# The second layer's gathered rows: scaled, split in two and summed in fp32r with one-hots as weights, and 16 more groups in sheets

## The chip, the cores and the metric

The kernel runs on one core of a Trainium2 chip. The time is that of one execution on the device, in microseconds (us); several runs give a median. TensorE (PE in the rows) does the matmuls, and its weight loads are listed apart as PEld. VectorE is DVE, ScalarE is ACT, GpSimd is POOL, and SyncE (SP) only issues DMAs here. SBUF is the on-chip memory, PSUM the one that TensorE writes.

## What is computed

`x` is 12500 x 256, with 200000 edges `src -> dst`, sorted by `dst`, with weights. One graph block and one expert block follow each other, both with a residual. The helpers for normalizing are left out here.

```
def hconv(x, src, dst, ew, w1, b1, w2, b2, g, b):
    h   = relu(x @ w1 + b1)
    msg = ew[:, None] * h[src]
    agg = segment_sum(msg, dst, num_segments=N)
    return relu(bn(agg @ w2 + b2, g, b))
x  = x0 + relu(bn(hconv(relu(bn(hconv(xn, ...))), ...)) + xn)     # xn = layernorm(x0)
x  = x + sum over 8 experts of softmax gate * three dense layers of layernorm(x)
```

The two calls of `hconv` are the two layers. The destination of edge number i grows about as the square of i / 200000, so the first groups of edges touch few nodes, and many edges go to each.

## The kernel before

The program is five blocks in a row: `first_layer` (layer norm, `x @ w1`, and the tables of the edges), `aggregate(0)`, `second_layer`, `aggregate(1)`, and, after the last norms, `experts`. Each block lists the instructions of every engine in order by hand; semaphores tie the engines. The change touches the tables in `first_layer` and the whole of `aggregate(1)`; `aggregate(0)` keeps its program.

**Edges.** 128 edges are a tile, 4 tiles a group (`GT`), 391 groups in all (`NG`). `src_col`, `rel_col` and `ew_col` hold for each tile a column with the source, the destination relative to the group's first one, and the weight. `FGL` says how many groups at the front are not gathered: 120 in layer 1 and 128 in layer 2. These are the hot groups, in **sheets**.

**Gathered groups.** For each of the other groups (271 and 263, `NQL`), numbered q:
- GpSimd issues four indirect DMAs (L1015, `gather`), each bringing 128 rows of `h` into one of 16 buffers `G` (they are called wst, f_xr and f_u in the rows). The first gather of group q waits for `g_mm` of group q-4.
- VectorE makes four one-hots of the relative destination (`onehots`, L1253), and multiplies them by the edge's weight (`weigh`, L1259). Both run two groups ahead (`AG` = 2), and `weigh` of q+2 stands behind the sum of q in VectorE's list.
- TensorE multiplies in fp32 the gathered rows, as weights, with the one-hots (L1099): for each half of the 256 channels four matmuls of 128 columns, each of them two records in the trace. The last one counts `g_mm`. The result has the channels on the partitions, as `agg` has them.
- VectorE adds it to the window of `agg` (L1379), and counts `g_add`.

**Sheets.** A sheet holds, for `count` segments of the node axis, `w` columns for each of the 98 blocks of 128 source nodes. It is a weight matrix. For each tile of a hot group TensorE makes a product (L1053, `hot_products`) from two one-hots, and VectorE adds it into the sheet (`hot_add`, L1297), in a place read from a register. ScalarE clears the cells of a segment (L1143), prepares the lower one-hots (`lows`, L1160 to L1167) and stores the finished segment. Then, for each sheet and each of the 98 blocks, a **unit** (L1067) multiplies in fp32 the block of `h` with its columns of the sheet, and the sum over the blocks stays in PSUM bank pF. Batches of four blocks are loaded by SyncE (`load`). `seg_add` (L1313) puts the segments into `agg`. Layer 2 uses the four sheets that layer 1 made, and one of its own.

**Chunks.** `agg` has 25 chunks of 512 nodes. When one is complete, ScalarE (`split`, L1213) and VectorE (L1322) split it in an upper and a lower half in fp32r, TensorE multiplies by `w2` (L1076), ScalarE copies back (L1220) and stores `z`, and VectorE takes statistics (L1329).

**Order.** `hot_q`, `unit_at`, `seg_at` and `order_q` are lists, worked out when the program is built from costs written by hand, that say behind which group q each hot tile, unit, segment and chunk stands, on every engine alike. In layer 2 the hot tiles stand behind groups 0 to 20 (`HOT_Q`), and the units end before group 243 (`UNITS_END`).

Of the kernel before, what the change touches and what calls it, by code (L numbers as in the profile page):

```python
def build(nc, a, out):
# [8 lines left out]
    P = 128  # L10
# [4 lines left out]
    TPC = 4  # L15
# [7 lines left out]
    GW = GB * P  # L23
    NB = -(-N // P)
# [7 lines left out]
              (48, [(4, 2, 7)])]  # L32


    MADE = [[3, 2, 1, 0], [4]]
    USED = [[3, 2, 1, 0], [3, 2, 1, 0, 4]]
# [13 lines left out]
    FG = FGL[1]  # L50
    seg_of = [k for k, (n, w, win) in enumerate(SEGS) for _ in range(n)]
# [13 lines left out]
    assert FG <= min(P, NG) and FGL[0] % 4 == 0 and FG % 4 == 0 and NB % 2 == 0 and NB // 2 * W_WIN <= CH  # L65
# [61 lines left out]
    FRONT_C = [3, 3]  # L127
# [14 lines left out]
    with top:  # L142
# [25 lines left out]
        xr = sb(top, "f_xr", [P, TPC, C])  # L168
        u = sb(top, "f_u", [P, KC, CH])
# [17 lines left out]
        src_col = sb(edges, "src_col", [P, GT * GW], i32)  # L187
        rel_col = sb(edges, "rel_col", [P, GT * GW])
        ew_col = sb(edges, "ew_col", [P, GT * GW])
# [18 lines left out]
        def first_layer():  # L208
            with ExitStack() as s:
                def in_agg(i, dt=fp32):  # L210
# [6 lines left out]
                col_row, rel_row, past_row, key_row, high_row, low_row = (agg[0:FG, 1, i * GE:(i + 1) * GE] for i in range(6))  # L217
                high_i = agg[0:FG, 1, 6 * GE:7 * GE].bitcast(i32)
                least_row, most_row, base_r, under_row, over_row = (agg[0:1, 1, i * GE:i * GE + GW] for i in range(7, 12))
                least = sb(s, "least", [1, 8])  # L220
                past_c = sb(s, "past_c", [P, 1])
# [4 lines left out]
                seg_row = sb(s, "seg_row", [1, P])  # L226
                last_row, win_row = sb(s, "last_row", [1, P]), sb(s, "win_row", [1, P])
                seg_c, shift_c = sb(s, "seg_c", [P, 3]), sb(s, "shift_c", [P, 1])
                tile_min, window_f = sb(s, "tile_min", [P, GT]), sb(s, "window_f", [P, GT])
                window_i = sb(s, "window_i", [P, GT], i32)  # L230
# [10 lines left out]
                H = [xr] + [sb(s, f"a_h{i}", [P, TPC, C]) for i in range(2)]  # L241
# [30 lines left out]
                         for lo in range(0, GB, per) for what in ("src", "ew", "dst")] + [("front", [0, 1])]  # L272
# [16 lines left out]
                with nc.Block() as block:  # L289
# [24 lines left out]
                    def _(g):  # L314
# [15 lines left out]
                        if FG < P:  # L330
                            g.memset(last_row[:, FG:P], 0.0)
                            g.memset(win_row[:, FG:P], 0.0)
# [46 lines left out]
                    def _(g):  # L379
# [5 lines left out]
                        for i in range(NCH + 4):  # L385
# [32 lines left out]
                            if i == I_BASE:  # L418
                                g.wait_ge(idx, WINDOW_I)
                                g.dma_start(window_dram, window_i[0:FG, :]).then_inc(window_st, 16)  # L420
# [5 lines left out]
                            if I_TURN <= i < I_TURN + NT:  # L426
                                what, bs = turns[i - I_TURN]
                                dstbuf = {"src": src_col, "ew": ew_col, "dst": rel_col, "front": None}[what]
                                g.wait_ge(side_p, TURNS + i - I_TURN + 1)
                                for n, gb in enumerate(bs):  # L430
                                    if what == "front":
                                        ins = g.activation(
                                            (key_col, low_col)[n][:, :].rearrange("p (j f) -> p j f", f=FG),
                                            pT[(i - 1) % 2][:, n * GE:(n + 1) * GE].rearrange("p (j f) -> p j f", f=P)[:, :, 0:FG],
                                            ACT.Copy)
                                        continue
# [6 lines left out]
                    def _(g):  # L443
                        for n in ("src", "dst", "ew"):
                            g.memset(raw[n][:, GB - 1, :], 0).then_inc(clear, 1)
                        for i in range(NCH + 4):
# [64 lines left out]
                            if i == I_REL:  # L511
# [15 lines left out]
                                if FG < P:  # L527
                                    g.tensor_copy(seg_row[:, FG:P], base_f[0:1, FG:P])
# [82 lines left out]
                    def _(g):  # L611
                        g.wait_ge(init, 2)
                        for i in range(NCH + 4):
# [61 lines left out]
                            if I_TURN <= i < I_TURN + NT:  # L675
# [5 lines left out]
                                if what == "front":  # L681
                                    g.wait_ge(idx, KEY)
# [1573 lines left out]
```

## Time and profile before

| what | us |
| --- | --- |
| median of 3 runs | 5287.32 (5284.51 to 5297.65) |
| the profiled execution, its own time | 5268.64 |
| its span, first to last instruction | 5266.8 |
| first gather of layer 2 starts | 1913.1 |
| block `aggregate(1)`, about | 1903 to 3461 |
| experts, about | 3530 to 5267 |

In the span TensorE is busy 4618.8 us (88%), VectorE 2545.1, ScalarE 2204.8 and GpSimd 2211.6. One slice of the page is 131.7 us, and a digit is the busy share of that slice in tenths. A row of windows gives the stretch, its length, and then for each engine the busy time and, in brackets, the number of instructions; the last three figures are the granted clock of TensorE as a share of full speed (1.00 is 2.4 GHz, 0.5 is 1.2 GHz), the busy share of the DMA engines, and GB/s. In a row of the timeline, the start and duration in us stand first, and in brackets how long the engine had been idle and what ended that; "issue" is time in which it waited for nothing that the profile shows, and "remote" a signal that the profile can't put down to an instruction. Durations overlap where matmuls are pipelined.

### The profile page before, as it was taken

The numbers are of one execution on the slowest core, as the hardware profiler recorded it, in microseconds if no ns is written. First come the engines' busy times: TensorE is split into PE (matmuls) and PEld (weight loads), VectorE is DVE, ScalarE is ACT, GpSimd is POOL, SyncE is SP. The second block draws the span as 40 slices with busy tenths as digits, with TensorE's granted clock in tenths as the row PEclk, the third lists the DMA queues.
The fourth block names the chain that finished last, engine by engine and source line by source line (L and its number), as shares of the span: only waits on it lengthen the run. The fifth ranks groups of instructions, "written<-read, shape, count | busy, mean of one in ns | idle before, by whom it ended". The sixth has DMA issues, their size and how long they took to land. (4 is left out here: it accounts for less than half of the span.)

```text
span 5266.8 us, 69886 instructions
## 1 busy us (share of the span) xinstructions
PE 4618.8 (88%) x25525; PEld 3797.5 (72%) x25525; DVE 2545.1 (48%) x5624; ACT 2204.8 (42%) x3514; POOL 2211.6 (42%) x2341
## 2 busy tenths in 40 slices
PE   7678998988899589888888888649999999999999
PEld 6666666777666476567775557638888888888888
DVE  7556566666333553111112122256666666666665
ACT  5544444544111352000000000057777777777777
POOL 1566666666666466666666666640000000000000
PEclk9889999999999799989999999869999999999999
DMA  5567775778755157556665556531111111111110
GB/s 169 154 187 252 254 254 186 244 235 277 232 210 197 51 200 250 191 188 219 206 224 196 198 201 217 160 100 29 29 33 33 33 33 25 30 28 33 33 28 15
DMA packets 591461, 767.86 MB, mean 146 GB/s; under 512 B 150928, under 2 KB 484219, under 8 KB 584718
## 3 DMA queue, kind: packets, MB, share of 16 engines
q1 hardware_dynamic: 328176, 378.73, 21.5%
q0 software_dynamic: 104016, 282.36, 17.0%
q10 hardware_dynamic: 158926, 102.28, 6.5%
q8 instruction: 206, 3.38, 0.3%
q14 instruction: 137, 1.12, 0.1%
HBM read 610.69 MB, written 139.88 MB: 143 GB/s over the span
## 5 line engine op out<-in xcount | busy, mean ns | idle before, releaser
L1067 PE MATMUL pf<-work 128*128 128x484 f32 (+4 forms) x3528 | 1231.9, 484 | 91.0 <-issue 48.6
L1015 POOL DMA_INDIRECT wst<-h,src_col x1072 | 1052.2, 981 | 520.2 <-issue 290.0
L1067 PEld LDWEIGHTS pf<-work 128*128 128x128 f32 x3528 | 651.9, 197 | 400.5 <-issue 304.2
L2059 DVE TENSOR_TENSOR f_hl<-f_hf,f_hh 128x1024 fp32r<-128x1024 f32 (+1 forms) x400 | 479.9, 1200 | 637.6 <-ACT f_hf L1922 637.4
L1213 ACT ACTIVATE ah<-agg 128x1024 fp32r<-128x1024 f32 (+1 forms) x50 | 51.8, 1037 | 1671.7 <-DVE agg L1379 1129.4
L1915 ACT ACTIVATE f_hh<-f_p,f_sh,f_sc 128x512 fp32r<-128x512 f32 (+1 forms) x800 | 571.7, 768 | 397.8 <-PE f_p L2157 396.4
L1099 PEld LDWEIGHTS ps<-oh,wst 128*128 128x128 f32 x4288 | 561.8, 204 | 164.0 <-issue 101.7
L1099 PE MATMUL ps<-oh,wst 128*128 128x128 f32 x4288 | 580.4, 289 | 98.0 <-issue 40.9
L1015 POOL DMA_INDIRECT f_xr<-h,src_col x534 | 522.4, 978 | 256.8 <-issue 144.9
L1015 POOL DMA_INDIRECT f_u<-h,src_col x528 | 516.0, 977 | 270.3 <-issue 141.3
L1379 DVE TENSOR_TENSOR agg<-agg,ps 128x64 f32 (+27 forms) x374 | 98.2, 263 | 1017.7 <-remote 622.5
L1922 ACT ACTIVATE f_hf<-f_p,f_sh,f_sc 128x512 f32<-128x512 f32 (+1 forms) x800 | 572.4, 775 | 0.0
L1297 DVE TENSOR_TENSOR agg<-agg,px 128x686 f32 (+4 forms) x512 | 352.7, 689 | 187.2 <-PE px L1053 79.2
L1379 DVE TENSOR_TENSOR agg<-agg,px 128x140 f32 (+24 forms) x160 | 45.3, 283 | 696.8 <-remote 487.3
L2071 DVE SCALAR_TENSOR_TENSOR f_x<-f_p,f_gate,f_x 128x256 f32<-128x256 f32 x784 | 324.5, 476 | 2.4 <-PE f_p L2212 2.4
L2212 PE MATMUL f_p<-Wo_hi,f_hh 128*128 128x256 f32 (+1 forms) x1568 | 317.7, 284 | 2.1 <-DVE f_x L2071 2.1
L2212 PE MATMUL f_p<-Wo_lo,f_hh 128*128 128x256 f32 (+1 forms) x1568 | 314.4, 282 | 0.0
L2212 PE MATMUL f_p<-Wo_hi,f_hl 128*128 128x256 f32 (+1 forms) x1568 | 314.2, 282 | 0.0
L2212 PEld LDWEIGHTS f_p<-Wo_hi,f_hh 128*128 128x128 f32 (+1 forms) x1568 | 250.7, 189 | 25.9 <-issue 11.0
L2157 PE MATMUL f_p<-f_hh,W_hi 128*128 128x512 f32 (+1 forms) x800 | 252.9, 397 | 1.2 <-ACT f_hf L1922 1.2
L2157 PE MATMUL f_p<-f_yh,W_hi 128*128 128x512 f32 (+1 forms) x800 | 248.5, 392 | 4.3 <-DVE f_yl L2010 2.4
L2157 PE MATMUL f_p<-f_yl,W_hi 128*128 128x512 f32 (+1 forms) x800 | 247.3, 390 | 0.0
(281 smaller groups left out, 7590.0 us busy)
## 6 DMA issues: line engine op xcount, KB each, us to landing
work<-h SPq DMA_DIRECT2D x216, 512.0 KB
work<-front SPq DMA_DIRECT2D x50, 1024.0 KB
work<-front SPq DMA_DIRECT2D x50, 968.0 KB
front<-agg ACTq DMA_DIRECT2D x24, 1600.0 KB
work<-front SPq DMA_DIRECT2D x50, 576.0 KB
work<-front SPq DMA_DIRECT2D x50, 512.0 KB
front<-agg ACTq DMA_DIRECT2D x11, 2200.0 KB
wst<-h,src_col POOLq DMA_INDIRECT x1072
```

Source lines behind the costliest of these rows:

```text
L1015: g.indirect_dma_start(G[t % R], None, h_dram[layer], bass.IndirectOffsetOnAxis(ap=src_col[:, col:col + 1], axis=0)).then_inc(ga[t % R], 16)
L1067: ins = g.matmul(pF[:, k, 0:count * w].rearrange("p (s c) -> p s c", c=w), HB[a % 2][0:r, n, k * P:(k + 1) * P], x, start=b == 0, stop=b = ...
L1099: ins = g.matmul(pS[bank_of[q]][:, k, :], G[t % R][:, k * P:(k + 1) * P], OH[t % RO], start=t == tiles_of[q][0], stop=t == tiles_of[q][-1])
L1213: g.activation(AH[n % 2][:, :, 0:nn], agg[:, :, c * CH:c * CH + nn], ACT.Copy).then_inc(z_hi, 1)
L1297: g.tensor_tensor(v, v, x, ALU.add).then_inc(hot_a, 1)
L1379: g.tensor_tensor(win, win, pS[bank_of[q]][:, :, 0:wide], ALU.add).then_inc(g_add, 1)
L1915: ins = g.activation(hhi[l][q % 2][:, m, 0:nn], p[:, m, 0:nn], ACT.Relu, bias=shift[l][:, col], scale=scale[l][:, col])
L1922: ins = g.activation(hf[l][:, m, 0:nn], p[:, m, 0:nn], ACT.Relu, bias=shift[l][:, col], scale=scale[l][:, col])
L2059: g.tensor_tensor(hlo[l][q % 2][:, :, 0:nn], hf[l][:, :, 0:nn], hhi[l][q % 2][:, :, 0:nn].bitcast(fp32), ALU.subtract).then_inc(f_lo[l], 1)
L2071: ins = g.scalar_tensor_tensor(X1[0:r, j, :], p3[0:r, j, :], gate[c % 2][0:r, j, e:e + 1], X1[0:r, j, :], ALU.mult, ALU.add)
L2157: ins = g.matmul(o[:, m, 0:nn], ww[:, k, m * P:(m + 1) * P], xx[:, k, 0:nn], start=i == 0 and k == 0, stop=i == 2 and k == KC - 1)
L2212: ins = g.matmul(p3[0:r, j, :], x[:, k, j * P:j * P + r], w[:, k, :], start=n == 0 and k == 0, stop=n == 2 and k == KC - 1)
```

## The change

- **More groups in sheets.** Sheet 4 gets eight segments in place of four, with windows of 8; a sheet 5 of four segments of 56 columns is new. `FGL` becomes 120 and 144. Layer 2 has 24 hot groups of its own (96 tiles) in place of 8 (32 tiles), and gathers 247 groups in place of 263. Since 144 is more than 128, the tables of the front are made in two blocks (`FB`) in `first_layer`. The columns of the tables are `TW` = 392 apart in place of 512.
- **The sums of layer 2.** ScalarE multiplies each gathered tile by its edges' weights and rounds it to fp32r (`upper_half`); VectorE makes the rest (`lower_half`), in fp32r too. TensorE takes the bare one-hots as weights and both halves as the moving data (`half_sums`): 8 matmuls of 256 columns, into one bank `pN`, with the destinations on the partitions. ScalarE copies that to SBUF (`take_sums`), TensorE turns it in two transposes (`turn_sums`), one group later, into the bank `pT`, and VectorE adds it to `agg` in the next iteration (`add_sums`). `weigh` and the clearing of the one-hots fall away.
- **Buffers.** In layer 2 the ring `G` has 12 buffers in place of 16, and the gathers wait for `g_lo` (VectorE's halves of group q-3) in place of `g_mm`. One-hots and halves have room for two groups. `xr` and `u`, which were gather buffers too, move to the experts' part of SBUF.
- **ScalarE's list.** In layer 2 the clears, `lows`, stores, zeroing (now in four parts) and chunk splits are set between the groups' copies by q (`halved_program`); before, they stood one after the other.
- **Order.** `HOT_Q` of layer 2 goes from 20 to 60, with a start at 6, `ZERO_Q` from 25 to 72, `FRONT_C` from 3 to 4, and a group counts 1100 in place of 1776 in the plan of the units. Products of chunks stand a group later.

```diff
-              (48, [(4, 2, 7)])]
-    MADE = [[3, 2, 1, 0], [4]]
-    USED = [[3, 2, 1, 0], [3, 2, 1, 0, 4]]
+              (48, [(8, 2, 8)]),
+              (56, [(4, 2, 8)])]
+    MADE = [[3, 2, 1, 0], [4, 5]]
+    USED = [[3, 2, 1, 0], [3, 2, 1, 0, 4, 5]]
...
-    HOT_Q = [194, 20]
-    ZERO_Q = [q + 5 for q in HOT_Q]
+    HOT_Q = [194, 60]
+    HOT_START = [0, 6]
+    ZERO_Q = [HOT_Q[0] + 5, HOT_Q[1] + 12]
...
-        R, RO = 16, 12
+        RING, RO = [16, 12], 12
...
                             if t % GT == 0 and t >= R:
-                                g.wait_ge(g_mm, E0 + t // GT - RG + 1)
+                                if layer == 0:
+                                    g.wait_ge(g_mm, E0 + t // GT - RG + 1)
+                                else:
+                                    g.wait_ge(g_lo, t // GT - RG + 1)
...
+                        def half_sums(q):
+                            wide = width(FGL[layer] + q)
+                            g.wait_ge(g_oh, E0 + q + 1)
+                            g.wait_ge(g_lo, q + 1)
+                            if q >= 1:
+                                g.wait_ge(g_out, q)
+                            for t in tiles_of[q]:
+                                onehot = OH_all[:, t % (HALF_G * GT), 0:wide]
+                                for n, x in enumerate((GH[t % (HALF_G * GT)], GL[t % (HALF_G * GT)])):
+                                    ins = g.matmul(pN[0:wide, :], onehot, x, start=t == tiles_of[q][0] and n == 0,
+                                                   stop=t == tiles_of[q][-1] and n == 1)
+                            ins.then_inc(g_mm, 1)
+
+                        def turn_sums(q):
+                            wide = width(FGL[layer] + q)
+                            g.wait_ge(g_out, q + 1)
+                            if q >= 1:
+                                g.wait_ge(g_add, E0 + q)
+                            for k in range(KC):
+                                ins = g.transpose(pT[:, k, 0:wide], sums[0:wide, k * P:(k + 1) * P], ident[0:wide, 0:wide])
+                            ins.then_inc(g_turn, 1)
+
+                        for q in range(NQ):
+                            if halved:
+                                if q >= 1:
+                                    turn_sums(q - 1)
+                                half_sums(q)
+                            else:
+                                whole_sums(q)
...
+                        def upper_half(q):
+                            for t in tiles_of[q]:
+                                e = F0[layer] + t
+                                col = e % GT * TW + e // GT
+                                g.wait_ge(ga[t % R], gathered_value(layer, t))
+                                if q >= HALF_G:
+                                    g.wait_ge(g_mm, E0 + q - HALF_G + 1)
+                                g.activation(GH[t % (HALF_G * GT)], G[t % R], ACT.Copy, scale=ew_col[:, col:col + 1]).then_inc(g_hi, 1)
+
+                        def take_sums(q):
+                            wide = width(FGL[layer] + q)
+                            g.wait_ge(g_mm, E0 + q + 1)
+                            if q >= 1:
+                                g.wait_ge(g_turn, q)
+                            g.activation(sums[0:wide, :], pN[0:wide, :], ACT.Copy).then_inc(g_out, 1)
...
+                            for q in range(HALF_G):
+                                upper_half(q)
+                            n_split = 0
+                            for q in range(NQ):
+                                take_sums(q)
...
+                                if q + HALF_G < NQ:
+                                    upper_half(q + HALF_G)
+                                while n_split < NCH and split_at[n_split] <= q:
+                                    split(n_split)
+                                    if n_split >= 1:
+                                        keep(n_split - 1)
+                                    n_split += 1
...
+                        def lower_half(q):
+                            for t in tiles_of[q]:
+                                e = F0[layer] + t
+                                col = e % GT * TW + e // GT
+                                g.wait_ge(g_hi, t + 1)
+                                ins = g.scalar_tensor_tensor(GL[t % (HALF_G * GT)], G[t % R], ew_col[:, col:col + 1],
+                                                             GH[t % (HALF_G * GT)].bitcast(fp32), ALU.mult, ALU.subtract)
+                            ins.then_inc(g_lo, 1)
```

On VectorE, iteration q of layer 2 is now: `add_sums(q - 1)`, `onehots(q + 2)`, the hot rows and adds of q, `lower_half(q + 2)`, the segments and the chunks.

## Rows read from the trace of the kernel before

**Rows 1.** The page, 40 slices of the span: TensorE's busy tenths.
```profile
PE   7678998988899589888888888649999999999999
```
**Rows 2.** Windows: two of layer 1's edges, two of layer 2's.
```profile
800.00:1300.00 500.00, 441.98 (x2552) 374.14 (x2551) 316.53 (x823) 240.76 (x575) 323.83 (x328) 0.97 0.73 236
1400.00:1750.00 350.00, 329.83 (x1581) 227.47 (x1580) 115.98 (x263) 39.96 (x41) 243.62 (x242) 0.99 0.56 189
2000.00:3300.00 1300.00, 1105.24 (x5594) 837.27 (x5592) 259.00 (x794) 53.18 (x55) 860.97 (x894) 0.92 0.62 208
3300.00:3440.00 140.00, 92.76 (x573) 86.56 (x574) 41.01 (x93) 11.93 (x12) 93.79 (x96) 0.85 0.49 155
```
**Rows 3.** Timeline, 3367 to 3383 us: one late signal and who waits.
```profile
3367.57 1.95 PE L1099 MATMUL ps<-oh,wst 128*128 128x128 f32 x16
...
3369.41 0.95 POOL L1015 DMA_INDIRECT f_xr<-h,src_col  x1 [0.30 <-issue]
...
3381.99 0.32 DVE L1379 TENSOR_TENSOR agg<-agg,ps 128x160 f32 x1 [10.17 <-remote]
3382.13 0.94 POOL L1015 DMA_INDIRECT wst<-h,src_col  x1 [2.98 <-remote]
```
**Rows 4.** Waits, 1950 to 3440 us: total us, times, longest.
```profile
DVE agg L1379 <- remote: 782.8, 121, 11.7
...
POOL wst L1015 <- remote: 90.1, 39, 3.0
...
POOL f_xr L1015 <- remote: 49.3, 24, 3.2
POOL f_u L1015 <- remote: 48.2, 22, 3.3
PE px L1099 <- issue: 48.0, 71, 3.4
...
PE ps L1099 <- issue: 37.8, 46, 3.4
```
**Rows 5.** Windows, TensorE alone, layer 2: L1099, L1067, L1053, in this order.
```profile
1900.00:3460.00 1560.00, 585.47 (x4204) 0.92 0.61 203
...
1900.00:3460.00 1560.00, 664.60 (x1960) 0.92 0.61 203
...
1900.00:3460.00 1560.00, 32.95 (x128) 0.92 0.61 203
```
**Rows 6.** Timeline of TensorE in the experts, fp32r matmuls of 256 columns.
```profile
4004.75 0.40 PE L2212 MATMUL f_p<-Wo_hi,f_hh 128*128 128x256 f32 x2
4004.99 0.40 PE L2212 MATMUL f_p<-Wo_lo,f_hh 128*128 128x256 f32 x2
```
**Rows 7.** Groups by form, experts: a transpose (busy us, mean ns).
```profile
L2117 PE MATMUL f_pm<-ident,f_y 128*128 128x128 f32 x194 | 26.2, 279 | 9.7 <-DVE f_y L2003 9.7
```
**Rows 8.** Groups by form, layer 2: unit records of three widths.
```profile
L1067 PE MATMUL pf<-work 128*128 128x484 f32 x388 | 178.2, 591 | 7.9 <-issue 6.4 <-DMA work<-front 1.2
...
L1067 PE MATMUL pf<-work 128*128 128x256 f32 x388 | 103.1, 406 | 26.7 <-DMA work<-front 14.7 <-issue 11.4
L1067 PE MATMUL pf<-work 128*128 128x192 f32 x388 | 76.0, 347 | 20.6 <-DMA work<-front 16.0 <-issue 4.7
```
**Rows 9.** Groups by form, whole span: the nearest operations on ScalarE and VectorE.
```profile
L1143 ACT ACTIVATE agg<-zero_col 128x4800 f32<-128x4800 f32 x4 | 16.8, 4192 | 3.5 <-PEq L1533 3.5
...
L401 ACT ACTIVATE a_y<-a_x,ln 128x256 f32<-128x256 f32 x73 | 31.5, 497 | 0.0
...
L1297 DVE TENSOR_TENSOR agg<-agg,px 128x686 f32 x180 | 154.8, 860 | 69.3 <-remote 30.7 <-PE px L1053 21.7 <-issue 14.2
L1268 DVE TENSOR_SCALAR hw<-agg,key_col 128x687 fp32r<-128x687 f32 x119 | 67.7, 569 | 0.0
...
L1969 DVE SCALAR_TENSOR_TENSOR f_x<-f_x,ln,wst 128x256 f32<-128x256 f32 x93 | 39.0, 481 | 3.7 <-DMA wst<-wst 1.5
```
**Rows 10.** Source L1015: the gathers, ns min, median, max.
```profile
L1015 POOL DMA_INDIRECT wst<-h,src_col x1072: 943/949/2242, 167.1 to 3437.7; - x179
```

More of the change, by code:

```diff
@@ L23, in build @@
     GW = GB * P
+    TW = NG + NG % 2
     NB = -(-N // P)
@@ L50, in build @@
     FG = FGL[1]
+    FB = -(-FG // P)
+    FR = [min(P, FG - b * P) for b in range(FB)]
     seg_of = [k for k, (n, w, win) in enumerate(SEGS) for _ in range(n)]
@@ L271, in first_layer @@
                 turns = [(what, list(range(lo, min(lo + per, GB))))
[L272 removed]
+                         for lo in range(0, GB, per) for what in ("src", "ew", "dst")] + [("front", [b]) for b in range(FB)]
                 NT = len(turns)
@@ L662, in _ @@
                                 g.wait_ge(idx, MIN)
+                                for b in range(1, FB):
+                                    g.transpose(side[0:1, b * P:(b + 1) * P], group_min[:, b:b + 1], ident[:, :])
                                 g.transpose(side[0:GB, 0:P], group_min[:, :], ident[:, :]).then_inc(side_p, 1)
@@ L702, in build @@
         NQL = [NG - f for f in FGL]
-        ga = [sem(f"g_ga{i}") for i in range(R)]
+        ga = [sem(f"g_ga{i}") for i in range(RING[0])]
         g_eq, g_oh, g_mm, g_add = sem("g_eq"), sem("g_oh"), sem("g_mm"), sem("g_add")
         oh_set = sem("oh_set")
+        g_hi, g_lo, g_out, g_turn = sem("g_hi"), sem("g_lo"), sem("g_out"), sem("g_turn")
         batch_in = [sem(f"batch_in{i}") for i in range(2)]
@@ L759, in build @@
             cost = [363 + 153 * hot(layer, t)[4] for t in range(NHOT[layer])]
-            hot_q.append([sum(cost[:t]) * HOT_Q[layer] // sum(cost) for t in range(NHOT[layer])])
+            start = HOT_START[layer]
+            hot_q.append([start + sum(cost[:t]) * (HOT_Q[layer] - start) // sum(cost) for t in range(NHOT[layer])])
         def hot_behind(layer, q):
@@ L790, in build @@
             cost = [4 * (3 + SHEET[i][0] * SHEET[i][1] // 6 * 5) for i in USED[layer] for b in range(NB)]
-            other = [16 * 111 + sum(max(224, NB * hot(layer, t)[4] * 9 // 10) for t in hot_behind(layer, q))
+            other = [(16 * 111, 1100)[layer] + sum(max(224, NB * hot(layer, t)[4] * 9 // 10) for t in hot_behind(layer, q))
                      + (560 if q > ZERO_Q[layer] else 0) for q in range(NQL[layer])]
@@ L1365, in _ @@
                             win = agg[:, :, bass.ds(base, wide)]
-                            g.wait_ge(g_mm, E0 + q + 1)
+                            if halved:
+                                g.wait_ge(g_turn, q + 1)
+                            else:
+                                g.wait_ge(g_mm, E0 + q + 1)
                             if q >= 1:
                                 g.wait_ge(g_add, E0 + q)
-                            if q >= 1 and (added := sum(len(adds_behind(layer, x)) for x in range(q))):
+                            if added := sum(len(adds_behind(layer, x)) for x in range(after)):
                                 g.wait_ge(f_add, S0 + added)
```

376 lines of the change are left out of this document (242 added, 134 removed).

## Prediction

> **What bounds the kernel now.** I read first the page's slices, to place the stages. The second layer's edge stage runs in slices 15 to 26 and the change lives there; the experts behind it are a flat band of TensorE work that no line of the diff shortens [rows 1]. Then the windows, which give the pace. Edges come in groups of four gathers. In 2000:3300 there are 894 gathers, so 1300 / 894 = 1.454 us for one and 5.82 us for a group. In 3300:3440, where the sheets are finished, TensorE's busy share falls from 85% to 66%, and the pace is 140 / 96 x 4 = 5.83 us. In the first layer behind its hot tiles (1400:1750) it is 5.79, and with hot tiles in it (800:1300) 6.10 [rows 2]. So the pace does not follow the matrix work.
>
> GpSimd alone would do a group in 5.02 us: a gather takes 0.95 us and the next starts 0.30 us later [rows 3]. The missing 0.8 us a group are waits at the ring of 16 buffers: 90.1 + 49.3 + 48.2 = 187.6 us before its gathers, over 1490 us, put down to a remote signal [rows 4]. What they wait for is seen in the timeline [rows 3]. The matmuls of one group end at 3369.52 (3367.57 and 1.95). Its sum on VectorE starts at 3381.99, after 10.17 us of idle time, and the gather four groups on at 3382.13: the signal g_mm came some 12 us after the end that the trace has for the matmuls. VectorE's sums sat 782.8 us "remote" in 121 such waits [rows 4]. So TensorE, VectorE and GpSimd are tied in one loop by g_mm, which comes late. TensorE may run two groups ahead of what VectorE has seen (weigh of q stands behind the sum of q-2), the ring four.
>
> **The change, part by part.** (1) *Groups.* FGL[1] goes from 128 to 144, so the second layer has 247 groups in place of 263 and 987 gathers in place of 1051. 64 x 1.454 = 93 us less, if the pace stays.
>
> (2) *TensorE's sums.* Before, a group is 16 records of 128 columns; 4204 records take 585 us [rows 5]. After, it is 8 matmuls of 256 columns in fp32r and two transposes. The nearest row is the experts' L2212, fp32r at 256 columns: starts 0.24 us apart for two, so 0.12 each [rows 6]. With breaks I take 0.13: 1974 x 0.13 = 257 us. The transposes are 494; the experts' cost 26.2 / 194 = 0.135 us each in a run of eight [rows 7]; I take 0.16, as here two stand alone: 80 us. Gain 585 - 337 = 248 us of TensorE.
>
> (3) *Sheets.* Sheet 4 goes from 192 to 384 columns, a sixth sheet of 224 comes. A block is four records. 192 columns cost 76.0 / 388 = 0.196 us a record, 256 cost 0.266, 484 cost 0.459 [rows 8]; on lines between these 384 cost 0.37 and 224 cost 0.23. So 98 blocks x 4 x (0.174 + 0.23) = 158 us more. Hot tiles go from 32 to 96, four matmuls each, at 0.26 us a record (32.95 us for 128 [rows 5]): 96 x 4 x 0.28 - 33 = 75 us more. TensorE's sum is -248 + 158 + 75 = -15 us: nearly nothing.
>
> (4) *ScalarE*, idle in this stage (53 of 1300 us [rows 2]), gets five copies a group. 128x256 from SBUF is 31.5 / 73 = 0.43 us, 0.50 alone [rows 9]; one from PSUM I take as 0.5. That is 2.3 us a group, hidden by the 5.8 us pace. *VectorE* loses weigh, which I count at nothing, and gets four scaled differences, 39.0 / 93 = 0.42 us each [rows 9], 1.7 us a group, hidden too: it is busy 20% of 2000:3300 [rows 2].
>
> (5) *Hot tiles crowd.* 96 tiles now stand in groups 6 to 60, 1.78 a group. Each costs VectorE a row (0.57 us at 687 columns) and an add (0.86 at 686), by width 0.65 and 0.97 at 784 [rows 9]: 1.78 x 1.62 = 2.9 us, and with 1.7 for the differences and some 0.5 for one-hot and sum 5.1 us. ScalarE has 12 clears of 5600 columns, 4.9 us each by the 4.19 us at 4800 [rows 9], between copies that TensorE waits for; before, nothing there was urgent. The nearest row is the first layer's hot stretch, 6.10 us a group at 63% VectorE. I take 6.2 for 54 groups: 54 x 0.4 = +22 us; ends 0 and 90 us.
>
> (6) *The new waits.* turn_sums of q-1 waits for g_out, that is for ScalarE's copy, that is for g_mm of q-1; behind it in TensorE's queue stand half_sums of q, hot products, units and chunk products, and for g_mm of q wait ScalarE, VectorE and, through g_lo, GpSimd. TensorE may thus lead by one group, where it had two. The cover is the units between half_sums and the turn: (664.6 + 158) / 227 = 3.6 us a group. A signal up to 3 us late is hidden, a later one shows. On the other side GpSimd's release comes from g_lo of group G-3, which needs g_mm of G-5 and some 3 us of halves, where it was g_mm of G-4: with groups of 5 us, 2 us more room. I set the two against each other and keep the pace; ends -0.65 and +0.5 us a group.
>
> (7) *Small.* TensorE idled 48.0 + 37.8 = 86 us before the sums' matmuls with nothing to wait for ("issue" [rows 4]). These records fall from 4204 to 1974 + 494 = 2468; if the gaps fall with them it is -35 us, if they are cover anyway 0; I take -10. Layer 1 has two more blocks of keys and one more step to prepare: +5 us, ends 0 and 15. The loads get 25 batches and wider sheets, by shape some 34 MB; 208 GB/s [rows 2] become some 230, and 800:1300 ran at 236 with a DMA share of 0.73 [rows 2], so I count nothing for it.
>
> The sum: -93 + 22 - 10 + 5 = -76 us. The profiled execution took 5268.6 us (span 5266.8), so 5193; the median of the runs is 5287.3, 18.7 us above it. I predict 5211, say **5210 us**.
>
> **A rule of the skill against the change.** The gathers' row shows 949 ns in the median and 2242 at most [rows 10]. From 2000:3300 to 800:1300 VectorE's share goes from 20% to 63%, much of it in sums with an input in SBUF or two, and the mean gather from 860.97 / 894 = 0.963 us to 323.83 / 328 = 0.987 [rows 2]. The Trainium skill, SBUF — State Buffer, "Who interferes with whom", says that a VectorE instruction with two SBUF inputs contends with a GpSimd one that reads SBUF, and that the loser blocks for the whole instruction. By that rule each difference could hold a gather for its 0.42 us; by the means it costs 0.02 us. The trace agrees in the direction, hardly in the size. I keep the means.
>
> **Rivals.**
> *A, the forecast:* same pace, fewer groups, 5210; ends 5150 and 5265 by the ends of (5) and (7). Chance 0.42.
> *B, lockstep:* TensorE's one-group lead meets the late signals. Half_sums plus turn are 1.4 us, units 3.6, and if a third of the signals come some 6 us late, (6 - 3) / 3 = 1 us a group shows, with 0.3 for clock and gaps 6.3 us. (6.3 - 5.82) x 247 = 119 us more than A: 5329. It turns slower above 5.82 + 76 / 247 = 6.13 us a group. For it: the 12 us of [rows 3]. Against: in 800:1300, with more work on TensorE, VectorE waits less. Chance 0.25; this is the case of the other sign.
> *C, the ring gets free:* the signals come sooner when TensorE is asked for less at a time, and GpSimd paces at 5.02 and contention, 5.17 us: 0.65 x 247 = 160 us less, 5050. Chance 0.18.
> *D, the crowd of (5) binds:* 7.5 us a group there, 54 x 1.3 = 70 us more than A, 5280: no change. Chance 0.10.
> *E, gathers blocked by VectorE:* each gather held by one difference, 0.95 + 0.42 + 0.30 = 1.67 us, 987 x 1.67 = 1648 us against 1436 (987 x 1.454), so 212 more than A, 5422. Against: 949 ns is the median now, with two such instructions a group. Chance 0.05. The Trainium skill's rule above, in its hard form, would give this case.
>
> **Range and chances.** Leaving out E and the far tails of B and C, the range is 5050 to 5365. Within 0.3% (16 us, about what this kernel's three runs can tell) counts as the same: 5271 to 5303. Faster: A nearly whole, C, a little of B and D: 0.65. Same: 0.09. Slower: most of B, E, and part of D: 0.26.
>
> **What would show it.** GpSimd's count in a 1300 us window: 894 if A, 1000 or more if C, 830 or less if B. Groups: 247 sums at the add's line, 987 gathers. The copies of 128x256 on ScalarE at 0.4 to 0.5 us and the differences at 0.42. For B, TensorE's idle time before the transposes, released by ScalarE, of 100 us and more. For D, clears and hot adds in the chain of the first 60 groups. For E, a gather's median above 1.1 us. Wrong altogether if TensorE's fp32r sums cost much more than 0.13 us, or if the late signals have to do with what I don't see here.

## The result: slower by 2.2%

The changed kernel takes 5410.3 us in the median (5389.4 to 5421.2), the kernel before 5288.2 in the same comparison. The ratio is 1.0224 (95% interval 1.0207 to 1.0241). The forecast of 5210 us missed by 200 us and had the wrong sign; 5410 lies above the range as well. The profiled execution took 5400.9 us (span 5399.0) against 5268.6 before, 132 us more.

The windows place the loss. After the name of the window stand its length, then the busy time and count of PE, PEld, DVE, ACT and POOL, then the granted clock, the DMA share and GB/s:

```profile
800.00:1300.00 500.00, 444.31 (x2550) 374.35 (x2549) 316.93 (x826) 239.00 (x564) 326.24 (x329) 0.97 0.74 235
1400.00:1750.00 350.00, 330.85 (x1558) 225.48 (x1557) 110.98 (x254) 38.48 (x39) 241.79 (x241) 0.98 0.56 189
2000.00:3300.00 1300.00, 1059.17 (x4413) 700.76 (x4412) 635.17 (x1485) 539.64 (x1225) 767.72 (x786) 0.90 0.69 230
3300.00:3440.00 140.00, 110.36 (x585) 99.92 (x583) 55.98 (x130) 44.85 (x106) 82.11 (x84) 0.93 0.75 244
```

Layer 1's two windows answer to [rows 2] within one gather. In 2000:3300 there are 786 gathers where there were 894: one in 1.654 us where it was 1.454, so 6.62 us a group in place of 5.82. Over the whole layer, 987 gathers take 1630.5 us, 1051 took 1528.8. The sum over the span: 64 gathers fewer, -93; the others 0.197 us slower each, +195; layer 1 starts 8 us later, the turn between the layers takes 8 more, the stretch behind the last gather 14 more. That is 132 us. Nearly all of the surprise is in the pace.

TensorE's busy time alone, line by line, in layer 2: the sums' matmuls, the turns, the sheets, the hot products:

```profile
1900.00:3600.00 1700.00, 320.02 (x1974) 248.37 (x1974) 0.88 0.65 217
...
1900.00:3600.00 1700.00, 84.82 (x494) 58.20 (x494) 0.88 0.65 217
...
1900.00:3600.00 1700.00, 812.72 (x2352) 458.34 (x2352) 0.88 0.65 217
...
1900.00:3600.00 1700.00, 106.91 (x384) 72.19 (x384) 0.88 0.65 217
```

Together 1324.5 us against 1283.0 for the sums, sheets and hot products in [rows 5]: 41 us more, and TensorE still has idle time. The engines that got new work are far from full (VectorE 635 and ScalarE 540 of 1300 us). So the reason isn't a full engine. The waits, 2000 to 3300 us (total us, times, longest):

```profile
ACT sums L1292 <- remote: 385.0, 56, 12.2
ACT sums L1292 <- PE ps L1164: 240.4, 86, 8.8
DVE agg L1556 <- remote: 191.3, 30, 11.0
POOL wst L1067 <- DVE gl L1420: 181.8, 50, 6.1
...
POOL rows L1067 <- DVE gl L1420: 128.5, 35, 9.9
PEld ps L1174 <- ACT sums L1292: 126.7, 35, 11.0
```

ScalarE waits for g_mm, VectorE for g_turn, GpSimd 310 us for the differences, TensorE before its turns for ScalarE's copy. "remote" is the late signal of [rows 3] again. One such case in the timeline (start, duration, engine, line):

```profile
2702.32 0.28 PE L1164 MATMUL ps<-gl,oh 128*54 128x256 f32 x1
...
2706.50 0.38 ACT L1292 ACTIVATE sums<-ps 54x256 f32<-54x256 f32 x1 [4.87 <-remote]
2706.50 0.39 DVE L1412 TENSOR_TENSOR oh<-lane,rel_col 128x224 fp32r<-128x224 f32 x1 [2.48 <-remote]
...
2706.93 0.33 PE L1174 MATMUL ps<-ident,sums 54*128 54x54 f32 x2 [1.55 <-ACT sums L1292]
```

The sums end at 2702.60. Both engines that wait for g_mm start at 2706.50, 3.9 us later, and only then TensorE's turn.

### The profile page after: what moved, and what is told of

Same layout as the page of the kernel before. It is cut to its first block and busy times, and to the rows that moved or that the text cites. A ratio compares the mean times of both kernels' runs of the same rounds, so it can differ in the third digit from the quotient of the medians.

```text
span 5399.0 us, 71671 instructions
## 1 busy us (share of the span) xinstructions
PE 4642.1 (86%) x24452; PEld 3705.7 (69%) x24452; DVE 2990.8 (55%) x6475; ACT 2776.6 (51%) x4904; POOL 2159.2 (40%) x2281
## 3 DMA queue, kind: packets, MB, share of 16 engines
q0 software_dynamic: 100944, 273.96, 16.3%
## 5 line engine op out<-in xcount | busy, mean ns | idle before, releaser
L1119 PE MATMUL pf<-work 128*128 128x484 f32 (+5 forms) x3920 | 1381.1, 491 | 122.9 <-DMA work<-front 101.1
L1067 POOL DMA_INDIRECT wst<-h,src_col x1203 | 1183.7, 984 | 697.7 <-issue 332.7
L1067 POOL DMA_INDIRECT rows<-h,src_col x867 | 854.0, 985 | 504.8 <-issue 233.5
L1465 DVE TENSOR_TENSOR agg<-agg,px 128x686 f32 (+5 forms) x576 | 417.8, 725 | 193.1 <-remote 82.2
L1412 DVE TENSOR_TENSOR oh<-lane,rel_col 128x144 f32<-128x144 f32 (+52 forms) x518 | 200.5, 387 | 214.2 <-remote 145.5
L1420 DVE SCALAR_TENSOR_TENSOR gl<-wst,ew_col,gh 128x256 fp32r<-128x256 f32 x659 | 277.3, 482 | 72.5 <-ACT gh L1285 52.5
L1151 PEld LDWEIGHTS ps<-oh,wst 128*128 128x128 f32 x2176 | 286.6, 206 | 41.7 <-issue 17.9
L1151 PE MATMUL ps<-oh,wst 128*128 128x128 f32 x2176 | 293.0, 291 | 18.9 <-DVE oh L1427 13.7
L1164 PE MATMUL ps<-gh,oh 128*36 128x256 f32 (+25 forms) x987 | 284.8, 316 | 18.8 <-DVE gl L1420 18.3
L1285 ACT ACTIVATE gh<-wst,ew_col 128x256 fp32r<-128x256 f32 x659 | 279.9, 496 | 16.3 <-DMA wst<-h,src_col 15.4
L1164 PE MATMUL ps<-gl,oh 128*36 128x256 f32 (+25 forms) x987 | 274.4, 305 | 1.4 <-issue 1.4
```

The source lines that it names most:

```text
L1067: g.indirect_dma_start(G[t % R], None, h_dram[layer], bass.IndirectOffsetOnAxis(ap=src_col[:, col:col + 1], axis=0)).then_inc(ga[t % R], 16)
L1119: ins = g.matmul(pF[:, k, 0:count * w].rearrange("p (s c) -> p s c", c=w), HB[a % 2][0:r, n, k * P:(k + 1) * P], x, start=b == 0, stop=b = ...
L1151: ins = g.matmul(pS[bank_of[q]][:, k, :], G[t % R][:, k * P:(k + 1) * P], OH[t % RO], start=t == tiles_of[q][0], stop=t == tiles_of[q][-1])
L1164: ins = g.matmul(pN[0:wide, :], onehot, x, start=t == tiles_of[q][0] and n == 0, stop=t == tiles_of[q][-1] and n == 1)
L1285: g.activation(GH[t % (HALF_G * GT)], G[t % R], ACT.Copy, scale=ew_col[:, col:col + 1]).then_inc(g_hi, 1)
L1465: g.tensor_tensor(v, v, x, ALU.add).then_inc(hot_a, 1)
```

## The experiments

Each run was compared with the kernel before on its own chip, whose median went from 5284 to 5335 us; so compare the ratios, not the times. The paces carry this difference of the chips too, up to 0.9%. "Late" is the time from the end that the trace has for the last matmul that signals to the increment in the semaphore records, over layer 2; the pace is that of layer 2, first to last gather. Records are missing for some increments, so the means are over some 190 to 260 of them. Where TensorE may be two groups ahead (the old sums, and e3, e5, e13, e14) an increment can belong to the group before, so there the real delays are longer. e4, e8 and e16 leave out the choice of the gathered rows.

| kernel | ratio to before | pace, us a group | g_mm late, mean (most), us |
|---|---|---|---|
| before | 1 | 5.82 | 2.86 (11.9) |
| changed | 1.0224 (1.0207 to 1.0241) | 6.61 | 1.76 (10.6), g_turn 1.24 |
| e1 six sheets, old sums | 0.9926 (0.9910 to 0.9943) | 6.12 | 1.63 (7.5) |
| e2 new sums, old sheets | 1.0285 (1.0264 to 1.0305) | 6.52 | 2.90 (14.3) |
| e3 second banks | 1.0207 (1.0187 to 1.0228) | 6.65 | 1.88 (12.4) |
| e5 e2 and second banks | 1.0248 (1.0217 to 1.0279) | 6.36 | 3.32 (15.3) |
| e6 bf16 halves | 1.0241 (1.0210 to 1.0272) | 6.59 | 1.92 (12.3) |
| e7 e6, deeper | 1.0248 (1.0218 to 1.0278) | 6.67 | 2.09 (21.4) |
| e13 e7 and second banks | 1.0210 (1.0193 to 1.0227) | 6.50 | 2.01 (16.8) |
| e9 fills of 128 | 1.0089 (1.0060 to 1.0118) | 6.33 | 1.57 (13.7) |
| e10 landed every third group | 1.0140 (1.0115 to 1.0164) | 6.47 | 1.21 (9.0) |
| e14 e13 and fills of 128 | 1.0094 (1.0071 to 1.0118) | 6.26 | 1.74 (19.8) |
| e15 fills of 256 | **0.9966** (0.9949 to 0.9983) | 6.08 | **0.03 (1.1)** |
| e11 e1 and fills of 128 | 0.9901 (0.9885 to 0.9918) | 6.03 | 1.59 (14.2) |
| e17 e1 and fills of 256 | **0.9894** (0.9877 to 0.9911) | 5.99 | 0.13 (2.5) |
| e18 e17, both layers | 0.9938 (0.9921 to 0.9954) | 5.99 | 0.30 (4.9) |
| e12 before and fills of 128 | 1.0006 (0.9993 to 1.0020) | 5.84 | 2.70 (14.3) |
| e4 changed, plain loads | 0.969 (one run) | 5.54 | 0.01 (0.0) |
| e8 before, plain loads | 0.932 (one run) | 4.52 | 0.01 (0.0) |
| e16 e1, plain loads | 0.974 (one run) | 5.56 | 0.01 (0.0) |

**One part at a time.** e1 takes the old sums back, e2 the old sheets.

```diff
-                halved = layer == 1
+                halved = False          # e1, with RING = [16, 16] and HOT_START = [0, 0]
-              (48, [(8, 2, 8)]),
-              (56, [(4, 2, 8)])]
+              (48, [(4, 2, 7)])]        # e2, with MADE and USED without sheet 5, HOT_Q = [194, 26]
```

> Groups and sheets of the change alone: 144 groups in sheets, six sheets, 96 hot tiles, but layer 2's sums as they were before (f32, weighed one-hots, 16 matmuls of 128 columns, ring of 16). Theory L (the new sums tie TensorE one group ahead of ScalarE's copy, and signals that come late show each time): the pace returns to 5.8 to 5.9 us a group, 247 groups, so 60 to 90 us under before, 5200 to 5230. Theory H (what binds is the chain copy, halves, differences between one group's signal and the next sums and the ring): the same, 5200 to 5230. Theory S (the wider sheets, their loads and the crowded hot tiles set the pace): it stays at 6.3 to 6.6 us a group, 5330 to 5400.

> The sums of the change alone: halves, fp32r sums and turns in layer 2, ring of 12, with the old sheets (128 groups, 263 groups gathered, 32 hot tiles, in groups 6 to 26). Theories L and H: pace 6.3 to 6.6 us a group over 263 groups, 130 to 200 us above before, 5420 to 5490. Theory S: 5.8 us a group, 5280 to 5310.

Fewer groups and more sheets together give -0.7%. That is less than the 60 to 90 us expected: the pace is 6.12 and not 5.8 to 5.9, so the sheets with the old sums cost a group some 0.25 to 0.3 us. The new sums cost 2.9% with the old sheets (e2) and 3.0% on top of the new ones (changed against e1), so theory S falls as the main cause. In 2000:3300 of e2 TensorE is less busy than in any other run:

```profile
2000.00:3300.00 1300.00, 919.11 (x3744) 605.43 (x3742) 529.42 (x1328) 458.13 (x1090) 772.83 (x799) 0.84 0.57 187
```

**Giving the lead back.** This was the mechanism of rival B.

```diff
-                pN, pT = banks[0][:, 0:C], pS[1]
+                pair_of = [0 if q <= hot_q[layer][-1] else q % 2 for q in range(NQL[layer])]
+                pN, pT = [banks[2 * i][:, 0:C] for i in range(2)], [pS[2 * i + 1] for i in range(2)]
...
-                                if q >= 1:
-                                    turn_sums(q - 1)
+                                if q >= 2:
+                                    turn_sums(q - 2)
```

> The changed kernel with a second bank for the sums, a second one for the turned sums and a second copy in SBUF, used in turn behind group 60 (before it the hot tiles hold these banks), and the turn of q-2 in place of q-1 ahead of the sums of q. TensorE may run two groups ahead again. Theory L: pace behind group 60 falls from 6.5 to 5.8 to 6.0 us, and the first 60 stay at 6.8: 187 x 0.5 = 95 us less, 5300 to 5330. Theory H: the halves of q+2 still stand behind the copy of q on ScalarE, so under 25 us less, 5385 to 5410. Theory S: no change, 5400 to 5415.

> The sums of the change with the old sheets (as e2_half128, 1.0285 of before), and with the second banks, second copy and later turn of e3_two_banks, in use behind group 26. In e2 TensorE is busy 68% and waits 164 of 600 us before the turns. Theory L (one bank for the sums keeps TensorE in step with ScalarE's copy): these waits go, the pace falls from 6.5 to 5.9 us over 237 groups, 140 us less: 1.000 to 1.008 of before. Theory H (halves of q+2 stand behind the copy of q, and the ring behind them): the wait moves to the sums and the gathers, pace 6.3 or more, 1.022 to 1.029.

e3 gives 0.2% and e5 0.4% over e2, where about 2% was expected; both lie inside the intervals. TensorE's waits before the turns do go: 67 of 600 us (2550 to 3150) in the changed kernel, 19 in e3. But something else takes their place. In e5 it can be seen:

```profile
2771.41 0.28 PE L1170 MATMUL ps<-gl,oh 128*54 128x256 f32 x1
...
2775.83 0.39 PE L1131 MATMUL px<-ah,hw 128*128 128x512 f32 x1
...
2776.49 0.40 PE L1131 MATMUL px<-ah,hw 128*128 128x512 f32 x1 [0.27 <-issue]
2776.67 0.95 POOL L1070 DMA_INDIRECT wst<-h,src_col  x1 [0.30 <-issue]
2777.19 0.19 PEld L1131 LDWEIGHTS px<-ah,hw 128*128 128x128 f32 x1 [1.17 <-issue]
...
2777.89 0.39 PE L1131 MATMUL px<-ah,hw 128*128 128x512 f32 x1 [1.00 <-issue]
2777.92 0.95 POOL L1070 DMA_INDIRECT wst<-h,src_col  x1 [0.30 <-issue]
...
2780.43 0.95 POOL L1070 DMA_INDIRECT wst<-h,src_col  x1 [0.30 <-issue]
...
2784.27 0.38 ACT L1299 ACTIVATE sums<-ps 54x256 f32<-54x256 f32 x1 [10.35 <-remote]
```

The sums end at 2771.69; the increment is recorded at 2784.25, 12.6 us later, and ScalarE starts at 2784.27. GpSimd's gathers follow each other at 1.25 us up to the one at 2780.43. Meanwhile TensorE, which could run on, starts one instruction every 0.70 us (2776.49, 2777.19, 2777.89), with no wait that the profile shows. So TensorE itself is held, not only the engines that wait for it. In 2000:3300 such starts, 0.69 to 0.71 us apart, number 132 in the kernel before, 114 in e12, 100 in e5, 49 in e13, 36 in e3 and 18 in e1, but 7 in the changed kernel, which stands waiting for ScalarE's copy instead. They number 4 in e15 and 0 to 2 with plain loads, both below. So with second banks and a longer lead part of one kind of idle time turns into the other. The Trainium skill, Perfetto Trace Analysis, "Optimizing Tensor Performance", advises to rotate independent sums through PSUM banks; e3 and e5 did that, and it was worth 0.2 and 0.4% here: the waits for the copy out of the bank went, and the held starts came in their place.

**More depth.** Halves in bf16 take half the room; e7 spends it on depth. (The sums of layer 2 are less precise in e6, e7, e13 and e14.)

```diff
-                    GH_all = sb(s, f"gh{layer}", [P, HALF_G * GT, C], f32r)
+                    GH_all = sb(s, f"gh{layer}", [P, HALF_G * GT, C], bf16)   # e6; GL_all, OH_all too
-        RING, RO = [16, 12], 12
+        RING, RO = [16, 16], 12          # e7, with HALF_G = 3
```

> The changed kernel with both halves and the one-hots kept in bf16 in place of f32r (less precise sums in layer 2, same instructions, same depths): a control for the next run. Both theories: within 0.4% of the changed kernel, 1.018 to 1.026 of before.

> As e6_bf16_control, but the room that bf16 frees is given to depth: halves and one-hots of three groups in place of two, and a ring of 16 gathers in place of 12. Still one bank for the sums. Theory H: pace from 6.6 to 6.0 us a group, 150 us less than the control, 0.992 to 1.000 of before. Theory L: under 40 us less, 1.014 to 1.022.

> e7_bf16_deeper (halves of three groups, ring of 16, in bf16) with the second banks and later turn of e3_two_banks: both couplings loosened at once. Lockstep theory (one-group lead and the halves' depth bind in turn): pace behind group 60 falls from 6.4 to 5.9 us, 90 to 120 us less than e7, 1.002 to 1.010 of before. Theory G (TensorE's signals are held up while gathers run back to back; depth makes the runs longer): within 40 us of e7, 1.016 to 1.028.

e7 is no better than its control, and bank and depth together (e13) are 0.3% under e6, within the intervals. Theories L and H fall as the main cause: some 15 us of 150 hang on them, as far as these runs can tell.

**No indirect gathers.** The same buffers, the same waits, the same queue and number of packets (100944 on the software queue in both), but GpSimd issues plain transfers of 128 adjoining rows.

```diff
-                            g.indirect_dma_start(G[t % R], None, h_dram[layer], ...).then_inc(ga[t % R], 16)
+                            lo = t * 37 % (N // P - 1) * P
+                            g.dma_start(G[t % R], h_dram[layer][lo:lo + P, :]).then_inc(ga[t % R], 16)   # layer 2 only
```

> The changed kernel, but in layer 2 each gather is a plain DMA of 128 rows that lie together, issued by GpSimd into the same buffer (leaves out the choice of rows). If the late signals of TensorE come with the indirect gathers, they are gone in layer 2 (median and mean under 0.1 us between the end of a group's matmuls and the copy of its sums) and the pace is set by TensorE's own work at some 4.5 us a group: 500 us less, about 4900. If they belong to the sheets' matmuls or to the profile, they stay at a mean of some 2 us, and the pace at 6 us or above: 5250 to 5400.

> The kernel before with layer 2's gathers as plain DMAs of 128 rows that lie together (leaves out the choice of rows). In e4 this took the late signals away. If they are what held the old form at 5.82 us a group, it falls to TensorE's own 5.0 us a group or under: 200 to 250 us less than before on the same chip. If 5.82 was set by GpSimd and DMA alone: 50 us or less.

> e1_whole144 with layer 2's gathers as plain DMAs (leaves out the choice of rows). With nothing held up, e8 (128 groups, old sums) ran at 4.5 us a group and e4 (the change) at 5.5. If the wider sheets and the crowd of hot tiles set the difference: 5.2 to 5.5 here. If the new sums and their waits do: 4.7 to 4.9 (TensorE's work of 822 us in place of 665).

No signal of TensorE in layer 2 is late any more. The same measure of lateness reads 0.01 us here, so it isn't made by the ends that the trace gives the matmuls. The paces were not those expected: e4 came to 5.54 us a group and 5168 us where 4.5 and 4900 were expected, e8 to 4.52 and 360 us less than before where 200 to 250 were. A plain load also takes GpSimd 0.53 us in place of 0.95, so not all of the gain is the signals'. And the order of the three kernels turns round: with nothing held up the six sheets cost 4% (e16 against e8), and the new sums nothing or less (e4 0.969, e16 0.974; one run each, on different chips). What a part of the change is worth depends on whether the gathers hold TensorE. My pace for e16 (4.7 to 4.9 by the sums, 5.2 to 5.5 by the sheets) came out on the sheets' side, 5.56.

**Room between the gathers.** In the changed kernel the late signals come where GpSimd has issued many gathers in a row. Of its 29 signals (g_mm, g_turn) over 6 us late in 2000:3300, 97% arrive in a pause of GpSimd, with 10 gathers back to back before; those under 0.3 us late have 4 before them. In the first layer's hot stretch, where GpSimd pauses every 4 or 5 gathers, none is over 6 us late. That alone doesn't show which causes which, as GpSimd also pauses when a late signal keeps the ring from coming free. So the next runs give GpSimd useless work.

```diff
+                            if layer == 1:
+                                if t:
+                                    g.wait_ge(paused, t)
+                                g.memset(b1_next[:, 0:128], 0.0).then_inc(paused, 1)     # e9; 0:256 in e15
```

> The changed kernel, with a fill of 128 columns of an unused buffer on GpSimd behind each of layer 2's gathers, some 0.2 us, so that gathers no longer follow each other at 1.25 us but at some 1.45 to 1.5. Theory G (a run of gathers back to back holds up TensorE's signals until GpSimd pauses; depth only makes the runs longer): the signals of 6 us and more go, the mean delay falls from 1.8 to under 0.7 us, and the pace from 6.6 to 6.0 us a group: 0.995 to 1.007 of before. If the delays have another cause, the fills add to the 6.6 us: 1.03 or more of before.

> The changed kernel, with GpSimd waiting in layer 2 after every third group until that group's rows have landed: one pause of some 2.3 us in 12 gathers. Theory G: the ring of 12 already ends its runs there, so delays and pace stay about as they are, 6.5 to 6.8 us a group: 1.018 to 1.032 of before. If only the mean rate of gathers mattered, it would do as much as the fills of e9.

> e1_whole144 (144 groups in sheets, the old sums, ring of 16) with the fills of e9. Theory G: the delays shrink here too, pace from 6.1 to 5.9 us: 0.980 to 0.990 of before, where e1 stood at 0.9926. Otherwise 1.00 or more.

> The kernel before with the fills of e9. Its pace is 5.82 us a group with 15% of the time in pauses of GpSimd. Theory G: a gather every 1.45 us is 5.8 a group with no pause needed, so no slower and perhaps a little faster: 0.99 to 1.003. Otherwise the fills add 0.2 us to each gather, up to 0.8 us a group or 200 us: 1.02 to 1.04.

> e13_banks_and_depth with fills of 128 columns behind the gathers as in e9. Theory G: 60 to 90 us less than e13, and with the loop loosened a pace of 6.0 us: 0.995 to 1.006 of before. If spacing and depth are two ways to the same gain: no less than the better of e9 (1.0089) and e13.

> e9_spread with fills of 256 columns, some 0.12 us longer each: a gather every 1.7 us, 6.8 a group by itself if it were never held. Theory G: the delays shrink further, but GpSimd's own pace is now above 6.3: 6.8 to 6.9 us a group, 1.03 to 1.035 of before; mean delay under 1.0 us. If 256 columns cost GpSimd less than 0.35 us, 1.01 to 1.02.

Work added to GpSimd makes the changed kernel faster: 1.3% with fills of 128 columns, 2.6% with fills of 256, which take it just below the kernel before (0.3%). The groups by form on GpSimd in 2000:3300, e9 and then e15 (count, busy us, mean ns, idle before):

```profile
L1068 POOL DMA_INDIRECT wst<-h,src_col x548 | 544.4, 993 | 200.3 <-DVE gl L1425 113.1 <-issue 87.2
L1068 POOL DMA_INDIRECT rows<-h,src_col x276 | 275.1, 997 | 95.9 <-DVE gl L1425 50.6 <-issue 45.3
L1073 POOL MEMSET b_next<- 128x128 f32 x823 | 188.0, 228 | 0.4
```

```profile
L1068 POOL DMA_INDIRECT wst<-h,src_col x569 | 574.0, 1009 | 101.2 <-issue 92.8 <-DVE gl L1425 8.5
L1068 POOL DMA_INDIRECT rows<-h,src_col x285 | 289.4, 1015 | 50.5 <-issue 47.1 <-DVE gl L1425 3.5
L1073 POOL MEMSET b_next<- 128x256 f32 x854 | 288.2, 337 | 0.5
```

GpSimd does 854 gathers and 854 fills in the time in which it did 786 gathers before, and its waits for the differences fall from 310 us to 12. And the waits of e15 have no "remote" among the largest: 

```profile
DVE gl L1425 <- ACT gh L1290: 307.2, 226, 5.6
ACT gh L1290 <- DMA wst<-h,src_col: 244.8, 153, 4.3
ACT sums L1297 <- PE ps L1169: 209.0, 86, 9.4
```

ScalarE now waits for gathers to land, and GpSimd has almost no idle time left but that between issues: the gathers set the pace. The timeline of e15 shows the regular beat and a prompt signal:

```profile
2700.00 0.95 POOL L1068 DMA_INDIRECT wst<-h,src_col  x1 [0.16 <-issue]
...
2700.95 0.33 POOL L1073 MEMSET b_next<- 128x256 f32 x1
...
2701.45 0.95 POOL L1068 DMA_INDIRECT wst<-h,src_col  x1 [0.17 <-issue]
...
2703.17 0.42 PE L1169 MATMUL ps<-gl,oh 128*58 128x256 f32 x1
...
2703.63 0.38 ACT L1297 ACTIVATE sums<-ps 58x256 f32<-58x256 f32 x1 [0.23 <-PE ps L1169]
```

A gather starts every 1.45 us at the closest; in e9 every 1.34, and there signals are still 1.57 us late in the mean. The step from late to prompt lies between these two. The distance of the gathers and the length of the fill change together here, and no run spaces the gathers by idle time alone. My own expectations missed in part: for e9 I had asked for a mean under 0.7 us and a ratio of 1.007 at most; for e15 I took the fill 0.25 us too long and expected a loss; e11 (6.03 us a group for 5.9) and e14 (1.0094 for 1.006 at most) gained less than expected. e10, whose waits for landed rows come to 2.6 us in 12 gathers, was to change nothing and gave 0.8%, less than the fills of e9, though its signals are less late in the mean (1.21 us against 1.57). So the mean alone doesn't give the time. e14 shows that depth adds nothing to the fills (1.0094 against 1.0089). e12 leaves the kernel before where it was, and its signals as late (2.70 us).

> e1_whole144 (144 groups in sheets, old sums) with fills of 256 columns behind layer 2's gathers, so one gather every 1.45 us as in e15. Theory G with a rate of 1.45 us a gather that the gathers can't pass: 5.8 to 5.95 us a group against 6.03 with fills of 128, signals under 0.1 us late: 0.980 to 0.988 of before. Otherwise the longer fills cost up to 0.4 us a group over e11 (0.9901): 1.00.

> e17 with the same fills behind layer 1's gathers too. Theory G: layer 1's signals, 1.7 us late in the mean, become prompt, and its pace goes from 5.94 to 5.85 us a group, up to 25 us less than e17. If layer 1 was bound by GpSimd's own 1.25 us in its hot stretch, the fills cost there: up to 30 us more than e17.

e17 is the lowest with the gathers in place, 0.9894: six sheets, the old sums, and the fills. That is above the 0.988 expected, with 5.99 us a group for 5.95 at most and signals 0.13 us late for 0.1. Its interval and that of e11 overlap. In layer 1 the fills cost 0.4% (e18): its signals come prompt (0.20 us in place of 1.72), but its pace goes from 5.96 to 6.06. So in layer 1 prompt signals bring no gain at this price. Perhaps a beat of 1.45 us leaves no time to catch up after other waits; no run tests that.

## Why the prediction was wrong

**What bounds the kernel before.** Rightly read: the pace is not TensorE's, and a loop of late g_mm ties three engines [rows 3, 4]. Not seen: where the lateness comes from, and that 5.82 us a group is 4 x 1.454. I held GpSimd's 5.02 us for a floor that prompt signals would reach (rival C). No run with these gathers went clearly below 5.8, with late signals (before and e12) or prompt ones (e15 at 6.08, e17 at 5.99). Whether the gathers themselves can't go faster isn't shown: in the runs with prompt signals the fills allow no more than one gather in 1.45 us, and the kernel before with fills of 256 wasn't run.

**(1) Groups.** 64 gathers less at 1.454 us, -93: as predicted. **(2), (3) TensorE.** The sums' matmuls cost 0.162 us each, not 0.13 (320 in place of 257 us), at a granted clock of 0.88. In the timeline those from 2701.45 on start 0.12 us apart at a granted clock of 1.00, those from 2713.60 on, soon after 4.9 us without a matmul, 0.21 us apart at 0.50. The turns cost 85 us (80), the sheets 813 (823), the hot products 107 (108). Sum +41 in place of -15: a small miss, and not the cause, as e2 shows. **(4) ScalarE and VectorE.** Copies 0.42 and 0.38 us, differences 0.42: right in size, and both engines have time to spare. But they aren't hidden: ScalarE's copy and VectorE's differences stand in the loop of (6), and TensorE and GpSimd wait for them. **(5) The crowd.** Groups 1 to 60 run at 6.8 us where the later ones run at 6.55 in the mean, so 0.23 a group for 0.4 predicted; in e15, 6.4 against 6.0. **(7) Small.** The "issue" gaps before TensorE's sums, 86 us, fell to 28 for sums and turns together, but nothing of it came through: TensorE waits 128 us for ScalarE's copies and 52 for the adds instead. In the kernel before 90 of the 132 starts 0.70 us apart are in these sums, so much of the 86 us was probably TensorE being held, and not a cost of its records. Layer 1 started 8 us later (5 predicted); 8 between the layers and 14 behind the last gather were not in the sum. The loads, counted at nothing, made TensorE's units wait 93 us where it was 35; e2, with the old sheets, has 36 us of this and loses no less.

**(6) The new waits** is the step that failed. "I set the two against each other and keep the pace; ends -0.65 and +0.5 us a group": the pace rose by 0.79, 195 us, with the crowd of (5) in it. The new sums and waits by themselves make some 0.65 to 0.7 with the old sheets (e2). The term was put at nothing because two estimated effects were set against each other. Rival B forecast 6.3 us a group and 5329 us by TensorE's lead of one group. Its signs came true: 786 gathers in the window, and 128 us of TensorE's waits before the turns for ScalarE. But with the lead given back (e3, e5, e13) 0.2 to 0.4% comes back, not 2%, so a sign that comes true doesn't show the cause. What the runs show in its place: the old form can bear the late signals, the new one can't. With gathers 1.25 us apart the new sums cost 3.0% (changed against e1); at 1.45 us, 0.7% (e15 against e17); with plain loads nothing. So some 120 of their 160 us come from the lateness; this is an estimate, as at 1.45 us the gathers set the pace of both forms and can hide a cost. The new form meets a late signal twice in each group's path (g_mm to the copy, g_turn to the add). That this is why it loses more is argued, not shown. Why it can't hide the delays even with more banks and depth is shown only as far as e5's timeline and the counts of held starts go: TensorE is itself held to one instruction in 0.70 us while its signals are.

**The contention rule.** "By that rule each difference could hold a gather": rival E. The gather's mean went from 0.963 to 0.98 us (groups by form) and its median stayed at 949 ns, beside four differences a group. The means were right, and E is out. The Trainium skill, SBUF — State Buffer, "Who interferes with whom", states the blocking for the whole instruction in its sentence on VectorE's 2-port modes; of two SBUF inputs it says that they contend with a GpSimd instruction that reads SBUF. The trace has the mean gather longer by 0.01 to 0.02 us.

**The chances.** 0.26 for slower was too little: for the tied loops I had one number (12 us late) that no step explained, and yet the likeliest case took the pace as fixed.

## What to carry to other kernels

When a signal arrives long after the work that gives it, find what it is late with before you count on a pace: here it was the spacing of another engine's gathers, and a fill that does nothing was worth 2.6%. A change that puts one more engine hand-over into each step may pay for such a lateness again, even if every engine has time to spare. And price a part both with the disturbance and without it, since the order of the variants can turn round.

## What the hardware showed

- In these traces TensorE's semaphore increments come late beside GpSimd's indirect gathers: with starts 1.25 us apart 1.2 to 3.3 us in the mean (g_mm) and up to 21; at 1.34 us 1.6 to 2.7; at 1.45 us 0.03 to 0.3. Before the first gather they are on time (0.01 us). Increments of VectorE and ScalarE in the same stretches are on time (0.01 us). Plain transfers over the same queue, four in 2.1 us, hold up nothing (e4, e8, e16: 0.01 us).
- Where TensorE may be two groups ahead, it starts an instruction only every 0.70 us in such a stretch, without a wait that the profile shows (132 such starts in 1300 us of the kernel before, 100 in e5, none to 4 in the runs with prompt signals). Increments of different matmuls can arrive together: in 2000:3300 of e5 72 of 482 within 0.06 us of another, in e15 none of 533.
- Which path TensorE's signals share with the gathers isn't shown, nor whether it is their spacing or the fill between them that helps. That two banks and deeper halves hardly help while the signals are late is shown, but not what holds the signals.
